# A two-layer gated block on one core: routing weights applied at the turned-back result of the first mixture, gathers adding into the residual

### What does this kernel compute?

```python
x = x + tanh(g_xattn[0]) * mixture8(layernorm(x), ctx)       # router on ctx, 8 experts, top 2, softmax of the two scores
x = x + tanh(g_ffn[0])   * mixture4(layernorm(x))            # 4 SwiGLU experts, top 2
x = x + tanh(g_xattn[1]) * attention(layernorm(x), ctx)      # 16 heads of 8
x = x + tanh(g_ffn[1])   * swiglu_fp4(layernorm(x))          # operands quantised to fp4 in blocks of 16

def mixture8(x, context):
    logits = einsum("bsd,de->bse", context, Wg) + bg
    scores, idx = top_k(logits, 2)
    weights = softmax(scores)
    h = relu(einsum("bsd,edf->bsef", x, W1) + b1)
    y = einsum("bsef,efd->bsed", h, W2) + b2
    return sum over e of y[e] * (weight of e, 0 where e is not among the two)
```

### What does the change do?

Each row of the slot table grows from 128 to 136 numbers: the token's 8 gates (the two softmax weights at their experts' places, zeros elsewhere) are scattered behind it. GpSimd forms these gates ahead of the scatters, so ScalarE's tanh for them moves ahead of the norming. The clearing of the table is issued with two rows per descriptor row in place of four. After a tile's rows are read back, VectorE picks the gate of the tile's expert (two small instructions per tile), and the copy of the turned-back result becomes a multiplication by that gate and by tanh(g). The gathers of the third stage add into the loaded residual by themselves, first result first; a second one waits until the first ones of its pair of rows have landed, and each group's gathers wait for the group's x. VectorE's mix and mix2 (8 instructions per group) are gone. The tiles of rows read back have buffers of their own.

```diff
--- before.py
+++ after.py
+ROW = D + E0
...
-DVE_AT = {"mix": -37.37, "ln": -30.97, "lnx": -24.4, "xnT": -18.39, "logits": -12.72, "places": -8.44, "gated": 1.52,
...
-        xs_dram, ys_dram = dram("xs_dram", (SLOTS, D)), dram("ys_dram", (SLOTS, D))
+        xs_dram, ys_dram = dram("xs_dram", (SLOTS, ROW)), dram("ys_dram", (SLOTS, D))
...
+        g2nd, one_owner = sb("g2nd", [P, B, E0]), sb("one_owner", [P, NTILE, E0])
+        xs = [sb(f"xs{i}", [P, TG, ROW]) for i in range(3)]
+        slot_pick, slot_gain = [sb(f"slot_pick{i}", [P, TG, E0]) for i in range(2)], [sb(f"slot_gain{i}", [P, TG]) for i in range(4)]
...
-            sp.dma_start(xs_dram.rearrange("(i p j) d -> p i (j d)", p=P, j=TG),
-                         zeros.unsqueeze(1).broadcast_to([P, NTILE, NT])).then_inc(xs_zeroed, 16)
+            sp.dma_start(xs_dram.rearrange("(i p j) d -> p i (j d)", p=P, j=TG // 2),
+                         zeros[:, 0:TG // 2 * ROW].unsqueeze(1).broadcast_to([P, 2 * NTILE, TG // 2 * ROW])).then_inc(xs_zeroed, 16)
...
+                    sp.wait_ge(slot_gain_made, i - 2)
...
-            sp.wait_ge(mixed, 2)
+            for j in range(TG // 2):
+                sp.wait_ge(gathered[j], 32 * K0)
...
+            pool.wait_ge(gtA_made, 1)
+            nc.gpsimd.tensor_scalar(gwA[:, 0, :], gtA[:, :], 0.5, 0.5, ALU.mult, ALU.add)
+            nc.gpsimd.tensor_scalar(gwA[:, 1, :], gtA[:, :], -0.5, 0.5, ALU.mult, ALU.add).then_inc(gwA_made, 1)
+            pool.wait_ge(gwA_made, 1)
+            pool.wait_ge(oh_made, 1)
+            row_gates = xall[:, :, D:ROW]
+            nc.gpsimd.tensor_tensor(row_gates, oh1[:, :, :], gwA[:, 0, :].unsqueeze(2).broadcast_to([P, B, E0]), ALU.mult)
+            nc.gpsimd.tensor_tensor(g2nd[:, :, :], oh2[:, :, :], gwA[:, 1, :].unsqueeze(2).broadcast_to([P, B, E0]), ALU.mult).then_inc(gwA_made, 1)
+            pool.wait_ge(gwA_made, 2)
+            nc.gpsimd.tensor_tensor(row_gates, row_gates, g2nd[:, :, :], ALU.add).then_inc(gwA_made, 1)
+            pool.wait_ge(gwA_made, 3)
...
-            pool.wait_ge(gtA_made, 1)
-            pool.wait_ge(gains_made, 2)
-            nc.gpsimd.tensor_scalar(gwA[:, 0, :], gtA[:, :], 0.5, 0.5, ALU.mult, ALU.add)
-            nc.gpsimd.tensor_scalar(gwA[:, 1, :], gtA[:, :], -0.5, 0.5, ALU.mult, ALU.add).then_inc(gwA_made, 1)
-            pool.wait_ge(gwA_made, 1)
-            nc.gpsimd.tensor_scalar(gwA[:, :, :], gwA[:, :, :], tg[:, 0:1], None, ALU.mult).then_inc(gwA_made, 1)
-
...
-                    else:
-                        pool.wait_ge(mixed, 2 * i)
-                    for j in range(TG):
-                        for c in range(K0):
-                            nc.gpsimd.indirect_dma_start(yg[:, j, c, :], None, ys_dram,
-                                                         bass.IndirectOffsetOnAxis(ap=slot[:, c, i * TG + j:i * TG + j + 1], axis=0)).then_inc(gathered, 16)
+                    pool.wait_ge(x_loaded[i % 2], 16 * (i // 2 + 1))
+                    for c in range(K0):
+                        for j in range(TG):
+                            if c == 1:
+                                pool.wait_ge(gathered[j // 2], 32 * (K0 * i + 1))
+                            nc.gpsimd.indirect_dma_start(xin[i % 2][:, j, :], None, ys_dram,
+                                                         bass.IndirectOffsetOnAxis(ap=slot[:, c, i * TG + j:i * TG + j + 1], axis=0),
+                                                         compute_op=ALU.add).then_inc(gathered[j // 2], 16)
...
-                act.dma_start(xall[:, i * B // 2:(i + 1) * B // 2, :], x[i * B // 2:(i + 1) * B // 2].rearrange("b s d -> s b d")).then_inc(xall_loaded[i], 16)
+                act.dma_start(xall[:, i * B // 2:(i + 1) * B // 2, 0:D], x[i * B // 2:(i + 1) * B // 2].rearrange("b s d -> s b d")).then_inc(xall_loaded[i], 16)
...
+            act.wait_ge(gdA_made, 1)
+            nc.scalar.activation(gtA[:, :], gdA[:, :], ACT.Tanh, scale=0.5).then_inc(gtA_made, 1)
...
-            nc.vector.tensor_tensor(oh1[:, :, :], oh1[:, :, :], eqA[:, :, :], ALU.mult)
-            link(nc.vector.tensor_tensor(oh2[:, :, :], oh2[:, :, :], eqA[:, :, :], ALU.mult))
-            nc.vector.tensor_reduce(slotf[:, 0, :], oh1[:, :, :], AX.X, ALU.add)
-            link(nc.vector.tensor_reduce(slotf[:, 1, :], oh2[:, :, :], AX.X, ALU.add))
+            nc.vector.tensor_tensor(lgA[:, :, :], oh1[:, :, :], eqA[:, :, :], ALU.mult)
+            link(nc.vector.tensor_tensor(eqA[:, :, :], oh2[:, :, :], eqA[:, :, :], ALU.mult))
+            nc.vector.tensor_reduce(slotf[:, 0, :], lgA[:, :, :], AX.X, ALU.add)
+            link(nc.vector.tensor_reduce(slotf[:, 1, :], eqA[:, :, :], AX.X, ALU.add))
...
+            link(nc.vector.tensor_tensor(one_owner[:, :, :], iota[:, 0, :].unsqueeze(1).broadcast_to([P, NTILE, E0]),
+                                         ownf[:, :].unsqueeze(2).broadcast_to([P, NTILE, E0]), ALU.is_equal))
...
+            def slot_gains(i):
+                dve.wait_ge(xs_loaded[i % 3], 16 * (i // 3 + 1))
+                link(nc.vector.tensor_tensor(slot_pick[i % 2][:, :, :], xs[i % 3][:, :, D:ROW], one_owner[:, i, :].unsqueeze(1).broadcast_to([P, TG, E0]), ALU.mult))
+                nc.vector.tensor_reduce(slot_gain[i % 4][:, :], slot_pick[i % 2][:, :, :], AX.X, ALU.add).then_inc(slot_gain_made, 1)
+
             xs_lo(0)
+            slot_gains(0)
             for n, i, c in tile_chunks():
...
                     xs_lo(i + 1)
+                    slot_gains(i + 1)
                 if c == 3 and 2 * E0 + i < NP:
                     split_lo(2 * E0 + i)
                 if c == 0 and 2 <= i <= NTILE + 1:
                     dve.wait_ge(y_turned, i - 1)
                     if i >= 4:
                         dve.wait_ge(y_stored[i % 2], 16 * (i // 2 - 1))
-                    nc.vector.tensor_copy(yn[i % 2][:, :], M[2 + i % 2][:, :]).then_inc(yn_made, 1)
+                    dve.wait_ge(slot_gain_made, i - 1)
+                    nc.vector.scalar_tensor_tensor(yn[i % 2][:, :].rearrange("p (j d) -> p j d", d=D), M[2 + i % 2][:, :].rearrange("p (j d) -> p j d", d=D), tg[:, 0:1],
+                                                   slot_gain[(i - 2) % 4][:, :].unsqueeze(2).broadcast_to([P, TG, D]), ALU.mult, ALU.mult).then_inc(yn_made, 1)
 
...
-                if what in ("mix", "mix2"):
-                    c = (what == "mix2") * 1
-                    dve.wait_ge(gathered, 16 * K0 * TG * (i + 1))
-                    dve.wait_ge(x_loaded[i % 2], 16 * (i // 2 + 1))
-                    if i == 0:
-                        dve.wait_ge(gwA_made, 2)
-                    v = xin[i % 2]
-                    if c == 1:
-                        dve.wait_ge(mixed, 2 * i + 1)
+                if what == "ln":
                     for j in range(TG):
-                        b = i * TG + j
-                        ins = nc.vector.scalar_tensor_tensor(v[:, j, :], yg[:, j, c, :], gwA[:, c, b:b + 1], v[:, j, :], ALU.mult, ALU.add)
-                    ins.then_inc(mixed, 1)
-                    if c == 1:
-                        dve.wait_ge(mixed, 2 * i + 2)
-                elif what == "ln":
-                    for j in range(TG):
+                        dve.wait_ge(gathered[j // 2], 32 * K0 * (i + 1))
                         ins = nc.vector.bn_stats(bn0[:, j, :], xin[i % 2][:, j, :])
                     link(ins)
...
-                    ins = nc.tensor.transpose(M[i % 2][:, j * P:(j + 1) * P], xs[i % 3][:, j, :], ident[:, :])
+                    ins = nc.tensor.transpose(M[i % 2][:, j * P:(j + 1) * P], xs[i % 3][:, j, 0:D], ident[:, :])
...
```

More of the change, by code:

```diff
@@ L51 @@
           "exp": 120.17, "pt": 124.92, "f_xt": 184.23, "f_g": 185.55, "f_ht": 202.94, "qs": 116, "rT": 144}
-DVE_AT = {"mix": -37.37, "ln": -30.97, "lnx": -24.4, "xnT": -18.39, "logits": -12.72, "places": -8.44, "gated": 1.52,
+DVE_AT = {"ln": -30.97, "lnx": -24.4, "xnT": -18.39, "logits": -12.72, "places": -8.44, "gated": 1.52,
           "swiglu": 3.35, "combine": 28.32, "last": 100.85, "back": 107.18, "a_ln": 107.28, "a_lnx": 108.79,
           "mask": 110.34, "q": 110.39, "max": 120.46, "o": 145.67, "wo": 149.7, "f_ln": 173.87, "f_x0": 177.59,
-          "f_x2": 179.55, "f_gu": 187.21, "f_h0": 192.03, "f_h2": 196.04, "f_dn": 212.4, "qs": 116.6, "rs": 142.5, "mix2": -34.4}
+          "f_x2": 179.55, "f_gu": 187.21, "f_h0": 192.03, "f_h2": 196.04, "f_dn": 212.4, "qs": 116.6, "rs": 142.5}
 POOL_AT = {"gather": -81.52, "ln": -28.71, "logits": 3.52, "acc": 31.22, "resid": 103.86, "a_ln": 105.86,
@@ L149, in flamingo_kernel @@
         minus_half = sb("minus_half", [P, B])
-        with nc.sbuf_tensor("xall", [P, B, D], fp32) as xall:
+        with nc.sbuf_tensor("xall", [P, B, ROW], fp32) as xall:
             pass
@@ L157, in flamingo_kernel @@
         late = sb("late", [P, HB * NT])
+        rT, OT = sb("rT", [P, P]), sb("OT", [P, P])
         with nc.sbuf_tensor("ctxT", [P, NG, NT], fp32) as ctx_turned_in:
@@ L188, in flamingo_kernel @@
```

(14 more changed lines are left out.)

### Where does the old version spend its time?

How to read it: one execution, slowest core, us unless ns; L and a number is a source line. 1 busy time by engine, 2 the same in 40 slices (tenths; PEclk the granted TensorE clock), 3 DMA queues, 4 the chain that set the end, 5 groups by cost and what they waited for, 6 DMA issues and landing times.

```text
span 1107.4 us, 17208 instructions
## 1 busy us (share of the span) xinstructions
PE 878.0 (79%) x4684; PEld 592.7 (54%) x4684; DVE 764.6 (69%) x2666; ACT 557.9 (50%) x1743; POOL 408.1 (37%) x501
## 2 busy tenths in 40 slices
PE   6441399999289798788789789888978988987767
PEld 6331288888155455555556455555655655544544
DVE  3625376665457688688689869968868986785545
ACT  2632166665122375556556556555555655655551
POOL 3377643333431303432613533443261341241230
PEclk9875599999689999999999999999999999999999
DMA  9699768765120110101201111010120001101100
GB/s 261 233 362 364 237 222 289 253 238 200 51 40 1 32 23 13 46 13 26 48 15 18 26 37 26 13 46 13 27 46 15 18 13 21 27 13 20 27 1 10
DMA packets 140339, 93.66 MB, mean 85 GB/s; under 512 B 79850, under 2 KB 120276, under 8 KB 136276
## 3 DMA queue, kind: packets, MB, share of 16 engines
q1 hardware_dynamic: 135092, 82.06, 25.1%
q0 software_dynamic: 4096, 8.40, 2.4%
q10 hardware_dynamic: 1056, 2.10, 0.7%
HBM read 59.46 MB, written 33.06 MB: 84 GB/s over the span
## 4 chain that ended last, share of the span: by engine, by line
PE 49%; DVE 19%; POOL 12%; ACT 9%; issue 9%; DMA 2%; SPq 0%; DVEq 0%; POOLq 0%; ACTq 0%
PE Y L1319 6%; PE U L1155 6%; POOL xs_dram L532 5%; PE U L1159 5%; PE U L1156 5%; PE M L1366 4%; ACT pr L777 3%; PE M L1393 3%; DVE xin L991 2%; PE OA L1378 2%; PE M L1405 2%; DVE M L1093 2%; DVE h L1033 1%; PE M L1361 1%; DVE h L1037 1%
## 5 line engine op out<-in xcount | busy, mean ns | idle before, releaser
L777 ACT ACTIVATE pr<-M,nmax 128x128 f32<-128x128 f32 x512 | 180.7, 369 | 80.9 <-DVE nmax L1093 80.4
L1093 DVE CUSTOM_DVE_ANT_0 M<-M,mneg 128x128 f32<-128x128 f32 x512 | 132.4, 319 | 27.5 <-PE M L1361 27.1
L782 ACT ACTIVATE pT<-M 128x512 f32<-128x512 f32 x128 | 76.6, 598 | 137.7 <-PE M L1366 137.6
L1319 PE MATMUL Y<-h,w_f 128*128 128x512 f32 x256 | 139.6, 632 | 0.0
L1155 PE MATMUL U<-xn_hi,w_hi 128*128 128x512 f32 x256 | 121.2, 474 | 11.0 <-DVE h L1037 9.2
L1033 DVE SCALAR_TENSOR_TENSOR h<-h,U 128x512 f32<-128x512 f32 x128 | 87.4, 683 | 37.0 <-ACT h L748 36.2
L777 ACT ACTIVATION_READ_ACCUMULATOR pr<-M,nmax 128x1 f32 x512 | 106.3, 208 | 0.0
L1366 PE MATMUL M<-ident,pr 128*128 128x128 f32 x512 | 83.1, 287 | 28.8 <-ACT pr L777 21.7
L748 ACT ACTIVATE h<-U 128x512 f32<-128x512 f32 x128 | 76.5, 598 | 56.3 <-PE U L1159 48.2
L1156 PE MATMUL U<-xn_hi,w_lo 128*128 128x512 f32 x256 | 103.6, 405 | 0.0
L1159 PE MATMUL U<-xn_lo,w_hi 128*128 128x512 f32 x256 | 103.3, 404 | 0.0
(11 more groups left out here) (318 smaller groups left out, 2024.9 us busy)
## 6 DMA issues: line engine op xcount, KB each, us to landing
wt<-w_dram SPq DMA_DIRECT2D x23, 1024.0 KB, 4.8
w_dram<-wt SPq DMA_DIRECT2D x8, 1024.0 KB, 8.9
xs_dram<-xr SPq DMA_DIRECT2D x1, 5888.0 KB, 20.6
ys_dram<-acc SPq DMA_DIRECT2D x12, 256.0 KB, 2.2
key_stack<-k_dram SPq DMA_DIRECT2D x192, 16.0 KB
wt<-k_dram SPq DMA_DIRECT2D x192, 16.0 KB
ys_dram<-part SPq DMA_DIRECT2D x11, 256.0 KB, 2.1
pr<-in_L_xattn_W SPq DMA_DIRECT2D x8, 256.0 KB, 6.4
```

The source lines that it names most:

```text
L777: done = nc.scalar.activation(pr[i % 2][:, c], bank[:, c], ACT.Exp, bias=nmax[i % 4][:, r:r + 1], scale=-1.0, accum_out=rsum[b % 2][:, HB ...
L782: nc.scalar.activation(pT[i % 2][:, :], bank[:, :], ACT.Copy).then_inc(emptied, 1)
L1093: ins = nc.vector.tensor_tensor_reduce(bank[:, c], bank[:, c], mneg[i // HB % 2][:, :], 1.0, BIG, ALU.add, ALU.min, nmax[i % 4][:, r:r + 1])
L1319: nc.tensor.matmul(Y[:, :], w2_f[:, e, cs], h32[i % 3][:, :], start=(c == 0), stop=(c == FC - 1)).then_inc(down_done, 1)
```

### What were the times without the change?

| | before |
|---|---|
| median of three | 1109.04 us |
| profiled execution, its own time | 1109.15 us |
| its span in the profile | 1107.4 us |
| PE busy | 878.0 us (79%) |
| DVE busy | 764.6 us (69%) |
| ACT busy | 557.9 us (50%) |
| POOL busy | 408.1 us (37%) |
| chain that ended last, by engine | PE 49%; DVE 19%; POOL 12%; ACT 9%; issue 9% |

### What happened to the run time?

The kernel now needs 0.51% more time.

The changed kernel takes 1115.41 us, median of nine (1111.68 to 1118.9), beside 1109.62 us for the kernel before, median of nine (1108.42 to 1111.11). The ratio is 1.0051, 95% interval 1.0033 to 1.0070: half a per cent slower, where faster was forecast. The profiled execution of the change is the slowest of its nine (1118.9 us), so its span is 9.4 us above that of before, while the medians differ by 5.8 us.

The account below looks back on a forecast made before the run. The prediction took PE and DVE, both nearly full in the third stage and waiting for each other, as the bound. It summed 1109 - 16 + 2 = 1095 us, between 1087 and 1106; faster 0.88, slower 0.06.

Parts of the forecast that it names:

- The second stage, counted as 0: Second stage: PE is busy all 65.00 us, DVE 39.90, so two small DVE instructions per tile hide; 0 us.
- The third stage, 16 us off for seven seams of 2.3 us: Third stage: taking DVE's mixing off the chain of waits gives 2.3 us at each of seven seams, 16 us off.
- The seam into the third stage, counted as 0: Entry to the third stage: two mixes of about 1.2 us go, a second landing, about half hidden, comes; 0 us.
- The start, 2 us on: Before the first scatter: gate work can slow DVE's slot arithmetic, and the clearing may end after the slots; 2 us on.
- The steady groups' gathers, 4 us longer within 10 us of slack: Steady groups: GpSimd's gathers last some 4 us longer, waiting for x and first landings; about 10 us idle follow.

### Why was the prediction wrong?

**The main cause.** The changed kernel is slower because of one new semaphore wait. SyncE may read the next tile's rows only when VectorE has picked the gate out of the rows three tiles back, and SyncE issues in order: the store of a finished tile and the next tile's weights stand behind that wait. With a fourth buffer for the rows, so that the wait looks one tile further back, the changed kernel took 1105.77 us in place of 1115.41, and its second stage 153.7 us in place of 165.1. With a wait like it as the only change, the kernel before took 1120.25 us in place of 1109.54.

**The second stage, counted as 0: this step failed.** It said that two small VectorE instructions per tile hide behind TensorE. They do: with the fourth buffer the stage takes 153.7 us with them and took 154.7 without. But the step weighed engine time alone, and read no row of SyncE's queue or of the weights' landing. The stage was full on TensorE only because each 1 MB of weights landed in time: 4.6 us from the last issue, which goes out 6.5 us before the tile's first product. The landing times of the weights and SyncE's timeline show that slack, 1.9 us, in the kernel before, and the diff has the new wait in plain sight. The wait sent the weights out 1.2 us later and made their landing 1.6 us longer, and TensorE waited 16 times for them, 11.1 us in all. The Trainium skill's page "DMA: Bandwidth & Descriptors", section "Issuing engines are not separate DMA queues", says that DMAs of all issuing engines run on the same 16 DMA engines and interleave. Here one engine, SyncE, issues all of them, and the trace agrees that they share: with row load and store issued 1.6 and 1.2 us ahead of the weights, the last landing takes 6.2 us in place of 4.6.

**The third stage, 16 us off for seven seams of 2.3 us: this step failed in its size.** It took the mix's 3.30 us on the chain of waits, seven times, and discounted it to 2.3. With the mixing alone left out of the kernel before, a steady group took 90.3 us in place of 91.0, both at TensorE's full clock: 0.7 us, about 4 us over the six groups that follow the first. That kernel was 12.8 us faster, near the 16 of the forecast, but by luck: 9.0 us of it came from the seam into the third stage and the first group, where the forecast had nothing. A chain shows which branch ended last and not by how much. GpSimd's quantising ended 1.7 us before the mix did (494.85 and 496.54 us) and with the mix gone its result is what TensorE and ScalarE wait for; it was itself what had drawn the mix out from 1.12 us. With one of GpSimd's steps left out and the mix kept, the mix took 2.18 us. The Trainium skill's page "GPSIMD Engine Reference", section "Key points", names this contention, between GpSimd and VectorE instructions with two SBUF inputs. The trace agrees: 3.30 us beside GpSimd's work and 1.12 without, for four instructions that read two operands from SBUF.

**The seam into the third stage, counted as 0: right in its sum by luck, not in its parts.** From the last store of the second stage to the instruction in which group 0 adds the output bias to the residual it took 78.2 us in place of 78.9. Leaving the mixing out of the kernel before gave 6.4 us there, and adding gathers took them back: made plain in the four-buffer kernel they gave 6.2 us. The step had only the mixes on one side and a second landing on the other. That second landing costs nothing: the second gathers follow the first 0.3 us apart, as all gathers do. The price lies in GpSimd's time for each, 1.54 us in place of 0.95, for the sixteen of groups 0 and 1, which now all stand on the chain of waits ahead of group 0's gates for the second mixture (only the first eight do with plain gathers), and in a landing of 3.2 us in place of 2.4.

**The start, 2 us on: right.** It cost 1.2 us, through the clearing, as forecast (24.5 us to land, 20.6 before). **The steady groups' gathers, 4 us longer within 10 us of slack: right in size, for another reason.** They last 14.6 us in place of 9.8 in a steady group and leave GpSimd 6.2 us of idle time. The step had them wait for x and for the first landings; there is no wait for a landing and 0.24 us for x, and the time is again 1.54 us in place of 0.95 for each of the eight.

**What is left.** With the wait one tile further back the change is worth 3.8 us (1105.77 against 1109.54), not 14: leaving the mixing out is worth 12.8, and the adding gathers take 8.1 of it (1105.77 against 1097.66 with plain ones).

### What carries over to other kernels?

A wait added to a queue that issues in order delays everything behind it, so a diff's new waits are priced by what stands behind them and by the slack of that: here a wait sent the weights behind it out 1.2 us later and behind traffic that made them land 1.6 us slower; they had 1.9 us to spare, and it cost 10 us over 23 tiles. A piece on the chain of waits is worth at most its lead over the branch that ends next; look for work of another engine that runs beside it and feeds the same consumer, and above all for work that drew the piece out. An addition folded into a DMA is not free for the engine that issues it: here each gather held GpSimd for 1.54 us in place of 0.95, so time the issue as well as the landing.

### What did the runs show of the hardware?

An adding gather of 128 rows is cut into more packets than a plain one: the software queue moved 11264 packets with the 64 adding gathers and 4096 with 64 plain ones. In both kernels 2048 of them belong to the 64 scatters of the first stage, which leaves 144 and 32 for each gather. GpSimd is busy 1.54 and 0.95 us for one.

TensorE's clock falls to 1.2 GHz once in most steady groups, for 3.4 or 6.8 us, near two gaps in TensorE's work: in one steady group of the kernel before it waited 0.92 us and then 1.75 us, and the clock fell at 444.8 us, 0.4 us before the second gap ended. The gaps alone do not decide it, since the group without a fall has them too (0.94 and 1.74 us). In the kernel before, the groups with a fall of 3.4 us follow each other every 92.4 to 92.6 us and the one without after 91.0 us, so that a fall costs some 1.5 us. The changed kernel's executions spread by 7 us (1111.68 to 1118.9), ten times what a steady group gains without the mix, so gains of that size are read group by group at the same clock.
